# GpSimd instead of ScalarE normalises x2's rows in the attention stages, with two pieces of GpSimd's work moved

**Profile.** One profiled execution on the slowest core, in us unless ns is written; L12 is line 12 of the kernel. 1 busy time (PEld: TensorE's weight loads), 2 busy tenths in 40 slices (PEclk: granted clock), 3 DMA queues, 4 the chain that ended last, 5 costly groups with the idle time before them and its releaser, 6 DMA issues. The chain is left out here.

```text
span 1111.7 us, 19338 instructions
## 1 busy us (share of the span) xinstructions
PE 958.0 (86%) x5725; PEld 366.5 (33%) x5725; DVE 910.5 (82%) x1983; ACT 816.7 (73%) x1555; POOL 663.4 (60%) x1061
## 2 busy tenths in 40 slices
PE   4699888989989999899998989889888999699970
PEld 2122212222222222222222222222216676476640
DVE  5788989989999999999999999999755577355666
ACT  2128878898888888888888888988866677467640
POOL 3833132675856768566675756635635667777772
PEclk9999999999999999999999999999979999899995
DMA  8759776756666565666656666523332454444556
GB/s 210 132 145 231 139 203 122 139 170 107 160 136 139 148 124 164 109 161 145 135 160 104 162 125 138 155 76 89 88 96 69 127 180 131 146 147 125 193 173 241
DMA packets 369049, 159.63 MB, mean 144 GB/s; under 512 B 290656, under 2 KB 333552, under 8 KB 365232
## 3 DMA queue, kind: packets, MB, share of 16 engines
q1 hardware_dynamic: 347376, 122.06, 48.5%
q0 software_dynamic: 9088, 18.76, 4.9%
q10 hardware_dynamic: 12480, 17.57, 4.5%
HBM read 87.85 MB, written 71.82 MB: 144 GB/s over the span
## 5 line engine op out<-in xcount | busy, mean ns | idle before, releaser
L1246 DVE TENSOR_REDUCE neg_max<-bank 128x1 f32<-128x512 f32 x1024 | 642.1, 680 | 55.3 <-PE bank L1989 53.3
L1755 ACT ACTIVATE probs<-bank 128x512 f32<-128x512 f32 x1024 | 544.7, 608 | 88.2 <-PE bank L2001 86.1
L1989 PE MATMUL bank<-Kt,Qt 48*128 48x512 bf16 x1024 | 340.3, 396 | 62.6 <-DVE neg_max L1246 47.4
L2001 PE MATMUL bank<-Qt,Kt 51*128 51x512 bf16 x1024 | 335.6, 390 | 9.8 <-ACT probs L1755 9.0
L2014 PE MATMUL bank<-probs,Vt 128*16 128x512 f32 x2048 | 274.9, 610 | 0.0
L1989 PEld LDWEIGHTS bank<-Kt,Qt 48*128 48x128 bf16 x1024 | 75.0, 94 | 402.1 <-DVE neg_max L1246 368.9
L1137 POOL DMA_INDIRECT y_dram<-y_rows,row_in x156 | 153.1, 981 | 58.0 <-issue 43.9
L1062 POOL DMA_INDIRECT rows_dram<-rows,slot x128 | 126.8, 990 | 45.6 <-issue 29.6
L1888 ACT ACTIVATE probs<-bank,w3b_cur 128x512 f32<-128x512 f32 x78 | 53.5, 688 | 57.3 <-PE bank L2090 57.3
L2001 PEld LDWEIGHTS bank<-Qt,Kt 51*128 51x128 bf16 x1024 | 77.2, 94 | 49.2 <-ACT probs L1755 44.1
L1639 DVE SCALAR_TENSOR_TENSOR probs<-bank,w3b_cur,probs 128x512 f32<-128x512 f32 x78 | 58.3, 748 | 39.4 <-ACT probs L1888 39.3
(11 more groups left out here) (234 smaller groups left out, 1224.9 us busy)
## 6 DMA issues: line engine op xcount, KB each, us to landing
o_dram<-o_sb ACTq DMA_DIRECT2D x64, 256.0 KB, 3.0
row_in<-rows_dram SPq DMA_DIRECT2D x39, 260.0 KB, 2.8
Qt<-q_dram SPq DMA_DIRECT2D x64, 128.0 KB
Kt<-k_dram SPq DMA_DIRECT2D x64, 128.0 KB
y_in<-y_dram SPq DMA_DIRECT2D x16, 512.0 KB, 4.9
q_dram<-q_parts SPq DMA_DIRECT2D x48, 128.0 KB, 4.8
k_dram<-k_parts SPq DMA_DIRECT2D x48, 128.0 KB, 5.5
rows_dram<-rows SPq DMA_DIRECT2D x4, 1040.0 KB, 5.6
```

Of the source, the lines that this page charges most:

```text
L1246: dve.tensor_reduce(neg_max[:, side, a, col:col + 1], score_a[m % 3][:], AX_X, ALU.max, negate=True).then_inc(s_max, 1)
L1755: act.activation(probs[:, 4 * (j % 2) + (k ^ 1)], score_b[n % 3][:], ACT.Exp).then_inc(s_exp, 1)
L1989: pe.matmul(score_a[m % 3][:], Qt[b % BUFS][first:first + ROWS, n, P * c:P * c + P], Kt[b % BUFS][first:first + ROWS, n], start=True, stop ...
L2001: pe.matmul(score_b[m % 3][:], Kt[b % BUFS][first:first + ROWS + PARTS, n, P * c:P * c + P], Qt[b % BUFS][first:first + ROWS + PARTS, n], ...
```

**Starting point.**

| what | value |
|---|---|
| median of three runs | 1117.55 us |
| lowest and highest run | 1116.47 and 1119.38 us |
| the profiled execution, its own time | 1113.42 us |
| its span in the trace | 1111.7 us |
| TensorE, busy share of the span | 86% |
| VectorE | 82% |
| ScalarE | 73% |
| GpSimd | 60% |
| mean granted clock of TensorE, share of full speed | 0.971 |

**Computes.**

```python
h = _layernorm(x, axis=-1) * (1 + ca) + sa
x = x + ga * _L0_attn_ref(h, Wq, Wk, Wv)        # this sum is x2
h = _layernorm(x, axis=-1) * (1 + cb) + sb      # the rows of the change
x = x + gb * _L0_ffn_ref(h, w1, b1, w2, b2, w3, b3, gate_w)
# in _L0_attn_ref, x there being h:
scores = jnp.einsum('bhqd,bhkd->bhqk', Q, K)
atten = jax.nn.softmax(scores, axis=-1)
y = out + x
return (y - mu) / jnp.sqrt(var + EPS)           # over the sample
```

**Patch.** In the attention stages ScalarE's four activations per sample that make `f_norm` (`front_norm2`, in quad 3) go. GpSimd makes the same tile with a broadcast multiplication and a broadcast addition of 128x512 (`norm_rows`). In GpSimd's list, the second call of `scatter` moves from before the row scaling (`front_rows`) to behind it, and from the stage with number 3 on `split_k` moves from before the first split of the maxima to behind it. The last two samples, whose rows are made among the expert blocks, stay as they were.

```diff
--- before.py
+++ after.py
@@ -387,6 +387,7 @@
         s_f_ve = sem("s_f_ve")
         s_f_rstd = sem("s_f_rstd")
         s_f_shift = sem("s_f_shift")
+        s_f_raw = sem("s_f_raw")
         s_f_norm = sem("s_f_norm")
         s_f_scaled = sem("s_f_scaled")
         s_h_row = sem("s_h_row")
@@ -990,6 +991,17 @@
                 pool.wait_ge(s_f_ve, f + 1)
                 pool.tensor_tensor(f_rstd[:], f_ve[:], neg_half[:, 0:TT], ALU.pow).then_inc(s_f_rstd, 1)
 
+            def norm_rows(f):
+
+                pool.wait_ge(s_f_shift, f + 1)
+                if f:
+                    pool.wait_ge(s_f_scaled, f)
+                pool.tensor_tensor(f_norm[:], x2_out[:], f_rstd[:].unsqueeze(2).broadcast_to([P, TT, D]), ALU.mult)\
+                    .then_inc(s_f_raw, 1)
+                pool.wait_ge(s_f_raw, f + 1)
+                pool.tensor_tensor(f_norm[:], f_norm[:], f_shift[:].unsqueeze(2).broadcast_to([P, TT, D]), ALU.add)\
+                    .then_inc(s_f_norm, TT)
+
             def front_rows(f):
 
                 par = f % 2
@@ -1071,19 +1083,23 @@
                     f_sums(b - 3)
                     front_power(b - 3)
                     f_move(b - 3)
+                if has(b, 3, NB):
+                    norm_rows(b - 3)
+                    front_rows(b - 3)
                 if has(b, 4, NB):
                     scatter(b - 4, 1)
-                if has(b, 3, NB):
-                    front_rows(b - 3)
                 if has(b, 2, NB + 1):
                     add_h(b - 2)
                 if has(b, 1, NB - 3):
                     split_q(b + 2)
+                if has(b, 1, 2):
                     split_k(b + 2)
                 if b == 2:
                     idle_rows(3)
                 if has(b, 0, NB - 1):
                     split_max(b, 0)
+                if has(b, 3, NB - 3):
+                    split_k(b + 2)
                 if b == 0:
                     x_rows(3)
                 if b == 1:
@@ -1796,8 +1812,6 @@
                     for q, what, ub, g in misc_uses(b):
                         if q == r - 1 and what == "max_rows":
                             max_move(ub, g)
-                    if r == 3 and has(b, 3, NB):
-                        front_norm2(b - 3, (0, 1))
                     if r == 13 and has(b, 1, WCOPY):
                         expert_first(b - 1)
                     if r == 14 and has(b, 2, NB - 1):
@@ -1809,8 +1823,6 @@
                     for q, what, ub, g in misc_uses(b):
                         if q == r and what in ("x_turn", "q", "k", "v", "max_rows", "h_turn"):
                             evacuate(what, ub, g)
-                    if r == 3 and has(b, 3, NB):
-                        front_norm2(b - 3, (2, 3))
                     done = r - 1 + QUADS - LAG
                     if 1 <= r <= LAG + 1 and done % 4 == 0 and has(b, 1, NB):
                         o_store(b - 1, done // 4 - 1)
```

**After the run.** New time over old: 1.0095, so slower.

| what | before | changed |
|---|---|---|
| median of the timed runs, same session | 1116.44 us | 1127.18 us |
| ratio, 95% interval | | 1.0095 (1.007 to 1.012) |
| span of the profiled execution | 1111.7 us | 1126.0 us |
| steady attention stage | 47.3 us | 48.06 us |
| VectorE busy in it | 44.2 us | 45.7 us |

The account below looks back on a forecast made before the run. VectorE's maxima were taken to set the pace, with only its idle time to win. About 0.5 us in 13 stages, 6.5 us, plus 0.7 us in the last, sum to 7.2 us: 1110.3 us, range 1104.5 to 1115.5 us.

Parts of the forecast that it names:

- VectorE's idle time and ScalarE's backlog bound the stage where the change acts: Middle attention stage, 47.30 us: VectorE's maxima set the pace; only its 3.1 us idle can be won, much where ScalarE has a backlog.
- TensorE's own work: VectorE's 1.00 us wait before its next maxima: the part not due to ScalarE is TensorE's work for K and stays.
- VectorE gets back 0.5 us a stage, in 13 stages: Stages with maxima: relieving ScalarE of some 1.8 us returns about 0.5 us each to VectorE, 6.5 us over 13.
- the one wait of TensorE that names ScalarE: TensorE's second score pass waits 0.31 us for an exponential; this was counted as won, with a little of the waits around.
- y comes about 1 us later and still in time; the maxima's split isn't late: GpSimd's list: y about 1 us later than 533.85 us, ahead of statistics at 535.92; maxima's split goes ahead of K's.
- K's parts end 3 us later, a full stage before they are used: GpSimd's K split, behind the maxima's: its parts end some 3 us later, a full stage before their use.
- The strongest way to the other side was y, too late by 0.4 us in each of 13 stages, with no gain: VectorE waits about 0.4 us for y in 13 stages, gain absent, about 1123 us; slower by over 0.3% had chance 0.06.
- The last attention stage brings 0.7 us: Last attention stage, without maxima but with a later wait of its own: counted as 0.7 us won.

**Why the prediction was wrong.**

The main cause of the measured slowdown is that K's split, moved behind the first split of the maxima, ran beside two small operations of VectorE that have both inputs in SBUF (the on-chip memory that both engines read), and blocked them: `y_dev` took 1.11 us instead of 0.18 and `tied` 0.85 instead of 0.21, 1.57 us more in each of 11 stages, on the engine that sets the pace. With that move alone made in the kernel before, a stage took 48.90 us instead of 47.30 and the kernel 1133.17 us against 1117.49. With the change as it is, but with no operation of VectorE left beside K's split that has both inputs in SBUF (two read one input from PSUM, where TensorE leaves its results; the others are placed behind the split), the kernel took 1109.68 us against 1116.02. The same edits of VectorE on the kernel before, with K's split moved too, gave 1116.34 us: they are worth nothing by themselves, and they take back the whole price of the move.

- **VectorE's idle time and ScalarE's backlog bound the stage where the change acts.** Right. VectorE's wait of 1.00 us behind TensorE's work for K shrank to 0.31 us. That is 0.69 us, more than the 0.31 us that I had put down to ScalarE: over half of what I had called TensorE's own work, which stays, went with it.
- **VectorE gets back 0.5 us a stage, in 13 stages.** The mechanism was right and the size too small. Taking the normalisation from ScalarE gave 0.8 us a stage, 47.4 to 46.6 us, in the pair of kernels in which nothing is blocked, and 48.90 - 48.06 = 0.84 us in the pair in which both operations are. I had counted the one wait of TensorE that names ScalarE and a little around it; two waits of VectorE shrank, by 0.69 and 0.14 us. A gain shows in 11 stages: the other two had but 0.6 to 0.9 us of idle time on VectorE and got the wait for y.
- **y comes about 1 us later and still in time; the maxima's split isn't late.** Right in the 11 steady stages: y came 1.1 us later, counted from the same operation of VectorE in its stage; it ended at 543.74 us, and its statistics began at 543.92. Wrong in the last two stages with maxima, which have no splits of Q and K: there VectorE was at y's place earlier and waited 1.1 us each time.
- **K's parts end 3 us later, a full stage before they are used.** This is the step that failed: it put the price of the moved split at nothing, and it was 1.57 us a stage. The sentence itself holds (they end 2.5 us later, and where nothing was blocked a stage with the split in either place took 47.4 us), but it asks who waits for K's parts, not what runs beside the operations that make them. The trace of before had the pieces: `y_dev` at 541.58 us lay just behind a K split that ended at 541.3, with the maxima's split at that moment, and 3.7 us of 128x512 work were being pushed onto it. The price of 1.57 us is twice the gain of 0.8, and a steady stage became 0.76 us longer, 48.06 us against 47.30. In the two traces the 11 stages with the moved split lose 7.9 us together, and the two with the late y 0.8 and 0.5 us. That makes 9.2 of the 10.7 us by which the medians differ; where the rest lies is not shown.
- **The strongest way to the other side was y, too late by 0.4 us in each of 13 stages, with no gain.** That is not how the loss came about. y was late in 2 stages of 13, by 2.2 us together, which is the smaller part of the loss, and the gain was there. Being slower had a chance of 0.06, and the way that it came, by a block on VectorE, was not among those weighed.
- **The last attention stage brings 0.7 us.** Not measured apart. From the end of the last maximum to the next `y_dev` it was 26.4 us before and 26.2 after.

The Trainium skill (SBUF — State Buffer, section "Who interferes with whom") states that a VectorE instruction with two SBUF inputs contends with a GpSimd instruction that reads SBUF, and that one with at most one SBUF input, outside the two-port performance modes, does not. This case agrees: `tied` with both inputs in SBUF took 0.85 us beside K's second subtraction, and with one input from PSUM 0.23 us beside Q's.

One kernel is not explained in full by this. With the change as it is, and only `y_dev` and `tied` reading one input from PSUM, a third operation, `y_sq`, was blocked in their place (1.15 us instead of 0.20). A stage took 47.5 us, less than the changed kernel's 48.06, and yet the median was the same, 1127.01 us, with mean granted clocks from 0.951 to 0.971 where the changed kernel had 0.962 to 0.968. What lowered the clock in those executions is not settled.

With K's split put back to its old place and the rest of the change kept, the kernel took 1137.54 us against 1117.49: TensorE then waited 2.1 us for the split maxima in ten of the stages. A stage at full clock took 48.10 us there, no less than in the changed kernel. So leaving K's split in its place was no way out once GpSimd had the normalisation; what was missing was to clear VectorE's side of the move.

**What to carry to other kernels.**

When work on GpSimd is moved in time, read VectorE's timeline in the stretch where it lands: a 0.2 us operation with two SBUF inputs in there can last until the GpSimd operation that it meets has ended. Compare VectorE's mean duration by group in both traces before looking at waits, since the blocked time shows as busy and as no idle time at all (here 927.6 us instead of 910.5, with 1983 instructions in both). A cleared block can move to the next such operation, as it did here from `y_dev` to `y_sq`, so clear the whole stretch. And check a slack in each kind of stage, not in the typical one alone: y was in time in 11 stages and 1.1 us late in the two that have less work.

**What the runs showed of the hardware.**

- Being small does not save an operation of VectorE: `y_dev`, one column, was held for 0.93 us and `tied`, 64 columns, for 0.64, each until GpSimd's 128x512 subtraction ended. The two maxima between them, read from PSUM, took 1.27 us beside K's split as they had before.
- Operations with a single tensor input were held too, in the last attention stage of the changed kernel. VectorE's timeline, then GpSimd's, which ran two operations of 1.25 us each in 2.51 us:

```profile
815.65 1.14 DVE L1479 TENSOR_SCALAR n_i<-n_i 1x24 int32<-1x24 int32 x1
816.83 1.19 DVE L1480 CAST rounded<-n_i 1x24 f32<-1x24 int32 x1
```

```profile
815.48 2.51 POOL L1018 TENSOR_TENSOR rows<-f_scaled,mod_all 128x512 f32<-128x512 f32 x2
```

- Each ends with one of GpSimd's two, at about 816.7 and 818.0 us. In the kernel before they took 0.17 us each; GpSimd had row stores there. The same holds in every trace: about 1.14 and 1.19 us in the four kernels with the normalisation on GpSimd, 0.17 us in the four with it on ScalarE. Whether these 2 us lengthen the kernel was not measured. The Trainium skill (SBUF — State Buffer, section "Who interferes with whom") names `cast` and `tensor_scalar` among those that can take the ports shared with GpSimd, when their operands meet further conditions; these two rows agree with that.
